# A graph network's adjacency build: blocks of 8 nodes for 16, one-hot rows made eight steps at a time, weights in three bf16 pieces, node ends beside the first hop

**Trace summary.** How to read it: one execution, slowest core, us unless ns; L and a number is a source line. 1 busy time by engine, 2 the same in 40 slices (tenths; PEclk the granted TensorE clock), 3 DMA queues, 4 the chain that set the end, 5 groups by cost and what they waited for, 6 DMA issues and landing times. The chain is left out here.

```text
span 6734.6 us, 78542 instructions
## 1 busy us (share of the span) xinstructions
PE 4694.9 (70%) x18462; PEld 2700.1 (40%) x18463; DVE 4130.7 (61%) x8100; ACT 2050.2 (30%) x3560; POOL 2483.9 (37%) x3086
## 2 busy tenths in 40 slices
PE   3999888799720377778467777766676766776675
PEld 1455444455410122224344444444444434444443
DVE  6998877500179999990355555555555554555556
ACT  0012222200122577761233233133333323333322
POOL 2000000000000000000277777647777746777772
PEclk9999999899855799999788888888888888888887
DMA  1012222377433111106477777547778746778782
GB/s 30 19 58 71 79 84 81 130 270 276 159 117 117 63 54 58 55 23 244 134 245 247 243 246 248 177 144 247 241 248 245 247 119 199 245 245 246 246 249 70
DMA packets 673434, 1097.40 MB, mean 163 GB/s; under 512 B 70232, under 2 KB 532802, under 8 KB 650578
## 3 DMA queue, kind: packets, MB, share of 16 engines
q1 hardware_dynamic: 592928, 929.20, 40.6%
q0 software_dynamic: 80432, 167.34, 10.0%
q10 hardware_dynamic: 2, 0.00, 0.0%
HBM read 699.10 MB, written 397.17 MB: 163 GB/s over the span
## 5 line engine op out<-in xcount | busy, mean ns | idle before, releaser
L1338 POOL DMA_INDIRECT gathered<-P,gather_idx x2352 | 2235.4, 950 | 627.5 <-issue 573.2
L1463 DVE TENSOR_TENSOR_SCAN running<-pen_rows,running,ps 128x512 f32<-128x512 bf16 x1170 | 1434.0, 1267 | 3.6 <-issue 0.5
L1510 ACT COPY run_rows<-ps 128x512 f32<-128x512 f32 x1176 | 631.0, 588 | 2121.2 <-PE ps L1350 2104.4
L1380 PE MATMUL ps<-span_counts,powers 128*128 128x448 f32 x2100 | 1034.4, 622 | 37.4 <-DVE update L1447 13.1
L1387 PE MATMUL ps<-ident,gathered 128*128 128x128 f32 x2352 | 430.6, 313 | 838.1 <-DMA gathered<-P,gather_idx 834.9
L986 PE MATMUL ps<-gat_share,gat_message 128*32 128x400 f32 x1600 | 563.0, 507 | 562.1 <-DVE gat_message L950 561.8
L1409 DVE COPY gather_idx<-src_cols 128x4 int32 (+1 forms) x600 | 117.8, 198 | 1330.5 <-PE ps L1387 1306.8
L361 PE MATMUL ps_windows<-cells_a,rows_a 128*128 128x400 f32 x1962 | 859.3, 520 | 0.0
L906 POOL PARTITION_ALL_REDUCE gat_best_all<-gat_best_all x1 | 0.4, 377 | 2159.3 <-issue 2159.3
L1387 PEld LDWEIGHTS ps<-ident,gathered 128*128 128x128 f32 x2352 | 304.3, 159 | 1219.4 <-DMA gathered<-P,gather_idx 1023.5
L1350 PE MATMUL ps<-ident,running 128*128 128x128 f32 x4704 | 737.4, 309 | 30.1 <-DVE running L1463 29.0
(11 more groups left out here) (282 smaller groups left out, 5343.5 us busy)
## 6 DMA issues: line engine op xcount, KB each, us to landing
extremes<-run_rows SPq DMA_DIRECT2D x588, 512.0 KB
pen_rows<-pens SPq DMA_DIRECT2D x294, 512.0 KB
ring<-AT SPq DMA_DIRECT2D x75, 1600.0 KB, 7.5
ring<-C SPq DMA_DIRECT2D x75, 1600.0 KB, 6.7
span_counts<-C SPq DMA_DIRECT2D x525, 224.0 KB, 4.4
C<-stage_c SPq DMA_DIRECT2D x25, 1600.0 KB, 7.1
AT<-stage_t SPq DMA_DIRECT2D x25, 1600.0 KB, 6.2
gathered<-P,gather_idx POOLq DMA_INDIRECT x2352
```

The costliest lines, as they stand in the source:

```text
L1338: pool.indirect_dma_start(out=got[:, u, q, :], out_offset=None, in_=st["P"], in_offset=bass.IndirectOffsetOnAxis(ap=idx[:, u, q:q + 1], ax ...
L1380: last = pe.matmul(ps[:, SUM + i, 0:SPAN], powers[:, u % 2, i, :], counts[:, u, :], start=start, stop=isinstance(turn, int) and turn == TU ...
L1463: last = dve.tensor_tensor_scan(run[:, u % 2, i, :], pen[:, half, i, u % 2 * EI:(u % 2 + 1) * EI], ps[:, IN + u % 2, :], start, ALU.add, op)
L1510: act.copy(rows[:, u, :, i, :], ps[:, BACK + 2 * (u % 2) + i, :].rearrange("p (q f) -> p q f", f=FEAT)).then_inc(s_rows.sem, 1)
```

**Old kernel.**

| | before |
|---|---|
| time, median of 3 (lowest to highest) | 6733.55 us (6732.44 to 6734.84) |
| profiled execution, span | 6734.6 us |
| TensorE matmul busy | 4694.9 us, 70% |
| VectorE busy | 4130.7 us, 61% |
| ScalarE busy | 2050.2 us, 30% |
| GpSimd busy | 2483.9 us, 37% |
| mean granted TensorE clock | 0.876 of full speed |

**Reference program.**

```python
def _spmm(edge_row, edge_col, edge_vals, emb):
    msgs = edge_vals[:, None] * emb[edge_col]
    return jax.ops.segment_sum(msgs, edge_row, num_segments=N_NODES)
acc = users_emb
emb = users_emb
for _ in range(HOP):              # HOP = 3
    emb = _spmm(edge_row, edge_col, edge_vals, emb)
    acc = acc + emb
return acc / (HOP + 1)
...
edge_index = jnp.stack([src, dst])
x = _layernorm(x + _L0_gnn_ref(x, src, dst, edge_weight), axis=-1)
x = _layernorm(x + _L1_gnn_ref(x, ..., edge_index), axis=-1)
x = _layernorm(x + _L2_gnn_ref(x, edge_index, ...), axis=-1)
x = _layernorm(x + _L3_gnn_ref(x, src, dst, ...), axis=-1)
```

**Patch.** Windows hold 8 nodes (200 cells), so there are 400 windows and 1,181 steps. Counts and weight sums of a window share one bank, of four in turn. VectorE makes the one-hots of eight steps with one instruction, all in bf16, and the weight is split into three bf16 pieces, each multiplied onto the one-hot rows; TensorE makes four bf16 products a step. The step tables are stored twice side by side, so that the broadcast operand has pairs of elements. The tile's turn is called one window later. The first stage gathers sources, destinations and weights with one transfer a group, and the node ends are found on VectorE and GpSimd during the first hop.

```diff
-WIN = 16
+WIN = 8
 CELLS = WIN * NT
...
+BANKS = 4
...
-        with nc.sbuf_tensor("steps", [P, 3, SG * P], FP32) as steps:
+        with nc.sbuf_tensor("steps", [P, 5, SG * P, 2], BF16) as steps:
...
-                pool.wait_ge(s_nidx, 1)
-                for g in range(NT):
-                    pool.indirect_dma_start(out=node_rows_i[:, g, :], out_offset=None, in_=io["dst_tiles"],
-                                            in_offset=bass.IndirectOffsetOnAxis(ap=node_tile_i[:, g:g + 1], axis=0)).then_inc(s_ngat, 16)
-
                 pool.wait_ge(s_sidx, 1)
                 for g in range(SG):
-                    for table, rows in ((io["src_tiles"], src_s), (io["dst_tiles"], dst_s), (io["wgt_tiles"], wgt_s)):
-                        pool.indirect_dma_start(out=rows[:, g, :], out_offset=None, in_=table,
-                                                in_offset=bass.IndirectOffsetOnAxis(ap=tile_of_i[:, g:g + 1], axis=0)).then_inc(s_sgat, 16)
+                    pool.indirect_dma_start(out=edges[:, g, :], out_offset=None, in_=io["edge_tiles"],
+                                            in_offset=bass.IndirectOffsetOnAxis(ap=tile_of_i[:, g:g + 1], axis=0)).then_inc(s_sgat, 16)
...
+                def twice(i, x):
+                    return dve.tensor_copy(pairs[:, i, :, :], x.unsqueeze(2).to_broadcast((P, SG * P, 2)))
+                dve.wait_ge(s_ev, len(fours))
+                link(twice(2, weight[:, :]))
+                link(dve.tensor_tensor(rest[:, :], weight[:, :], pairs[:, 2, :, 0], ALU.subtract))
+                link(twice(3, rest[:, :]))
+                link(dve.tensor_tensor(weight[:, :], rest[:, :], pairs[:, 3, :, 0], ALU.subtract))
+                link(twice(4, weight[:, :]))
...
-                def make(slot):
-                    def col(i):
-                        return now[:, i, slot:slot + 1]
-                    dve.tensor_scalar(cells_c[:, slot, :], st["cell_iota"][:, :], col(0), None, ALU.is_equal)
-                    dve.tensor_scalar(cells_a[:, slot, :], iota_f[:, :], col(0), None, ALU.is_equal)
-                    dve.tensor_scalar(rows_c[:, slot, :], st["cell_iota"][:, 0:P], col(1), None, ALU.is_equal)
-                    dve.tensor_scalar(rows_a[:, slot, :], iota_f[:, 0:P], col(1), col(2), ALU.is_equal, ALU.mult).then_inc(s_made, 1)
...
+                def counted(width):
+                    return iota[:, 0:width].rearrange("p (c two) -> p c two", two=2).unsqueeze(1).to_broadcast((P, BATCH, width // 2, 2))
+
+                def step(i, batch, width):
+                    return st["steps"][:, i, bass.ds(batch * BATCH, BATCH), :].unsqueeze(2).to_broadcast((P, BATCH, width // 2, 2))
...
+                def make(batch, part, first=False):
+                    slots = slice(part * BATCH, (part + 1) * BATCH)
+                    if not first:
+                        dve.wait_ge(s_used, batch - 1)
+                    dve.tensor_tensor(paired(rows[:, 0, slots, :]), counted(P), step(1, batch, P), ALU.is_equal).then_inc(s_rows, 1)
+                    dve.tensor_tensor(paired(cells[:, slots, :]), counted(CELLS), step(0, batch, CELLS), ALU.is_equal)
+                    dve.wait_ge(s_rows, batch + 1)
+                    for i in range(3):
+                        last = dve.tensor_tensor(paired(rows[:, 1 + i, slots, :]), paired(rows[:, 0, slots, :]), step(2 + i, batch, P), ALU.mult)
+                    last.then_inc(s_made, 1)
...
-                    pe.wait_ge(s_made, k + 1)
-                    at = pe.snap(half, min_val=0, max_val=512)
-                    pe.matmul(ps[:, bass.ds(at, CELLS)], rows_c[:, slot, :], cells_c[:, slot, :], start=False, stop=False, skip_group_check=True)
-                    pe.matmul(ps[:, bass.ds(at + SUMS, CELLS)], rows_a[:, slot, :], cells_a[:, slot, :],
-                              start=False, stop=False, skip_group_check=True).then_inc(s_used, 1)
+                def step(k, slot, batch):
+                    if slot % BATCH == 0:
+                        pe.wait_ge(s_made, batch + 1)
+                    at = pe.snap(bank, min_val=0, max_val=(BANKS - 1) * 512)
+                    pe.matmul(ps[:, bass.ds(at, CELLS)], rows[:, 0, slot, :], cells[:, slot, :], start=False, stop=False, skip_group_check=True)
+                    weighted = ps[:, bass.ds(at + CELLS, CELLS)]
+                    for i in range(3):
+                        last = pe.matmul(weighted, rows[:, 1 + i, slot, :], cells[:, slot, :], start=False, stop=False, skip_group_check=True)
+                    if slot % BATCH == BATCH - 1:
+                        last.then_inc(s_used, 1)
                     with pe.If_eq(ends_at, k + 1):
 
+                        w = pe.snap(window, min_val=0, max_val=NWIN - 1)
+                        pe.load(ends_at, st["ends_row"][0:1, bass.ds(w + 2, 1)])
                         mark(at, False).then_inc(s_win, 1)
                         pe.reg_add(window, window, 1)
-                        pe.reg_alu(half, half, 512, ALU.bitwise_xor)
+                        pe.reg_alu(bank, bank, 512, ALU.add)
+                        pe.reg_alu(bank, bank, (BANKS - 1) * 512, ALU.bitwise_and)
+                        pe.wait_ge(s_free, pe.snap(window, min_val=1, max_val=NWIN))
+                        mark(pe.snap(bank, min_val=0, max_val=(BANKS - 1) * 512), True)
                         pe.reg_add(left, left, -1)
                         with pe.If_eq(left, 0):
-                            transposes()
-                        w = pe.snap(window, min_val=1, max_val=NWIN)
-                        pe.load(ends_at, st["ends_row"][0:1, bass.ds(w + 1, 1)])
-                        pe.wait_ge(s_free, w * 2)
-                        mark(pe.snap(half, min_val=0, max_val=512), True)
+                            transposes(pe.snap(tile_no, min_val=0, max_val=NT - 1))
+                            pe.reg_add(tile_no, tile_no, 1)
+                            pe.reg_mov(left, PER)
...
-                pe.reg_mov(left, PER)
+                pe.reg_mov(left, PER + 1)
...
+def node_ends(nc, io, st, ctx):
...
+    def gpsimd(pool):
+        pool.iota(node_p1_i[:, :], pattern=[[P, NT]], base=1, channel_multiplier=1).then_inc(s_iota, 1)
+        pool.wait_ge(s_idx, 1)
+        for g in range(NT):
+            pool.indirect_dma_start(out=node_rows[:, g, :], out_offset=None, in_=io["dst_tiles"],
+                                    in_offset=bass.IndirectOffsetOnAxis(ap=node_tile_i[:, g:g + 1], axis=0)).then_inc(s_got, 16)
+
+    def vector(dve):
...
+        for g in range(NT):
+            link(dve.tensor_scalar(junk[:, :], last_f[:, :], node_p1[:, g:g + 1], 0.0, ALU.is_lt, ALU.add,
+                                   accum_out=node_tile[:, g:g + 1]))
+        dve.tensor_copy(node_tile_i[:, :], node_tile[:, :]).then_inc(s_idx, 1)
+        dve.wait_ge(s_got, 16 * NT)
+        for g in range(NT):
+            link(dve.tensor_scalar(junk[:, 0:P], node_rows[:, g, :], node_p1[:, g:g + 1], 0.0, ALU.is_lt, ALU.add,
+                                   accum_out=node_cnt[:, g:g + 1]))
...
-        spread(nc, st, st["AT"], x if hop == 0 else en, et)
+        if hop == 0:
+            with ExitStack() as ctx:
+                spread(nc, st, st["AT"], x, et, node_ends(nc, io, st, ctx))
+        else:
+            spread(nc, st, st["AT"], en, et)
```

More of the change, by code:

```diff
@@ L83, in windows_and_steps @@
         slo_f = sb("slo_f", [P, SG, P], FP32)
-        tabs = (key_f, slo_f, wgt_s)
+        weight = sb("step_weight", [P, SG * P], FP32)
+        rest = sb("step_weight_rest", [P, SG * P], FP32)
         dst_cur = sb("dst_cur", [P, EP // P], INT32)
@@ L89, in windows_and_steps @@
         zero_row = sb("zero_row", [1, P], FP32)
-        psT = [ctx.enter_context(nc.psum_tensor(f"psT{i}", [P, 512], FP32)) for i in range(2)]
+        psT = [ctx.enter_context(nc.psum_tensor(f"psT{i}", [P, 512], FP32)) for i in range(4)]
+        src_s, dst_s, wgt_s = edges[:, :, 0:P], edges[:, :, P:2 * P], edges[:, :, 2 * P:3 * P].bitcast(FP32)
+        pairs = st["steps"]
+        fours = [(g, min(4, SG - g)) for g in range(0, SG, 4)]
         s_const = sem("p0_const")
@@ L200, in _ @@
[L200 to L206, removed]
@@ L216, in _ @@
[L216 to L222, removed]
+                pe.wait_ge(s_const, 4)
+                pe.wait_ge(s_sgat, 16 * SG)
+                n = 0
+                for table, ready in ((wgt_s, None), (slo_f, s_slo), (key_f, s_key)):
+                    if ready is not None:
+                        pe.wait_ge(ready, 1)
+                    for g, count in fours:
+                        if n >= 4:
+                            pe.wait_ge(s_ev, n - 3)
+                        for q in range(count):
+                            last = pe.transpose(psT[n % 4][:, q * P:(q + 1) * P], table[:, g + q, :], st["ident"][:, :])
+                        last.then_inc(s_tr, 1)
+                        n += 1
@@ L224, in _ @@
             @block.scalar
             def _(act):
```

(105 more changed lines are left out.)

158 lines of the change are left out of this document (74 added, 84 removed).

**After the run.** Change in run time: +3.4%.

The kernel became slower: 6966.68 us (median of four runs, 6963.01 to 6971.15) against 6734.19 us, a ratio of 1.0344 with a 95% interval of 1.033 to 1.0359. That is 232 us more, where 268 us less were forecast and the range ended at 6,600 us.

What follows compares the result with a forecast made beforehand. TensorE was taken to pace the build, needing 970 us: 210 us saved there and near 58 us ahead of it, in all 268 us. Predicted 6,460 us, 8 in 10 between 6,310 and 6,600.

Steps and rivals of the forecast that it cites:

- I allow 0.42 us for weight loads and issue: Build: each of 1,181 steps, four bf16 products of 200 columns streaming in 0.34 us, was priced at 0.42 us: 496 us.
- 400 ends at 0.87 us: Build: each window's end adds 0.87 us on TensorE whatever the window's width, so 400 ends are 348 us.
- products and VectorE alone, neck and neck: Build before the change: TensorE (824 + 174 = 998 us) and VectorE run level, about 1,180 us with VectorE's waits.
- 125 us were expected: Build: the tiles' transposes, called one window later, keep about 125 of the 182 us that VectorE waited.
- nearly all at the turns: Build before the change: VectorE's 182 us of waiting for TensorE fall nearly all at the 25 tiles' transposes.
- the prediction's own form: Build after the change: TensorE's steps (496 us), ends (348 us) and kept transpose waits (125 us), 970 us needed.
- The way to slower that the prediction named: Build: 200-column products still take 0.17 us and tile waits stay 182 us; build 1,333 us, kernel 6,830 us; slower 0.05.
- 520 us were expected: Build: VectorE's 148 batches of 5,696 elements at twice the f32 rate for bf16 take 520 us.
- 58 expected: Ahead of the build: counts and gathers leave the path, less doubled copies and the split, saving near 58 us.
- the node ends are free beside the first hop: First hop: the work moved beside it from ahead of the build is hidden.

**Why the prediction was wrong.**

The main cause of the 232 us: TensorE's instruction stream (the register, branch and load instructions that its sequencer works off between the products), not the products, paces the build of the changed kernel, and blocks of 8 nodes double the number of window ends, where one PSUM bank is closed and the next opened, the dearest thing in that stream. Steps with an end (tiles' turns apart) went from 175 of 1.66 us to 375 of 2.00 us, 459 us more, against 179 us won in the plain steps and 53 us ahead of the build. Two experiments show that the stream is the pace: two register instructions more in each of the 1,181 steps made the kernel 240.8 us slower, 0.102 us apiece and nothing hidden, while leaving out half the products made it no faster (a span of 6972.4 us against 6963.9 us).

Point by point:

- The step that failed first: "I allow 0.42 us for weight loads and issue". The price of a step was read from how long its products stream, 0.34 us for four of 200 columns. A plain step takes 0.64 us in the median, since two address computations, one sum and one jump take 0.62 us of the stream. At 0.68 us in the mean, the loop's own jumps included, 1,181 steps are 804 us instead of 496 us. In the kernel before, much the same four instructions ran beside 0.84 us of products, so the profile's pace did not show them; the change shortened the products below them (at the lower clock, where they take 0.67 us, to about their length).
- The step that failed second: "400 ends at 0.87 us", the time that a window's end adds to a step. It adds 2.00 - 0.68 = 1.32 us here, 528 us instead of 348 us. The 0.87 us read from the kernel before was what was left after the products still queued had covered part of the end's work: there the stream needs 2.32 us for a step with an end, and its lead over the products covers 0.66 us of them; in the changed kernel it needs 2.02 us, and 0.02 us are covered. With two more register instructions a step, the kernel before shows this cover shrink to 0.23 us: its plain steps grew by 0.04 us, its steps with an end by 0.59 us. The prediction held that products and VectorE alone, neck and neck, set the pace of that kernel; at its window ends the stream did.
- The tiles' turns (25 transposes after a tile's last window) were near: a step with one takes 8.08 us, 6.08 us more than a step with an end, and 24 of them are 146 us where 125 us were expected, as the rest of the 182 us that VectorE waited for TensorE in the kernel before. These were not nearly all at the turns, as was read: 128 us of them were. By the prediction's own form the build is then 804 + 528 + 146 = 1,478 us, and 1,476 us were measured.
- The way to slower that the prediction named, weight loads setting the pace of the shorter products, would have made 6,830 us, 137 us too few, and it is not what happened: with half the products, and so half their weight loads, left out the build was no shorter.
- The low granted clock is not the cause either. In the mean of the build it fell from 0.98 to 0.60 of full speed (its two levels are 1.2 and 2.4 GHz), while TensorE waited 162 us for its own stream ahead of the steps' first products. A wide product of zeros added to each step brought it to 0.90, and the kernel took 6963.64 us instead of 6966.68 us; and the changed kernel's own plain steps take 0.66 us at the upper level and 0.68 us at the lower.
- Right: bf16 one-hots eight steps at a time took VectorE 527 us where 520 us were expected, but VectorE then waits 958.6 us, so nothing of it reached the end. Right too: the build starts 52.7 us earlier (58 expected), and the node ends are free beside the first hop; put into a block of their own they cost 92.7 us.

What the change could have been follows from the same reading. With windows of 16 nodes and all the rest kept, a step's products are 0.67 us long again and cover its stream, the ends halve, and the kernel took 6588.55 us; with three small cuts in the register instructions and closing products 6474.99 us, 0.9604 of the kernel before (0.9588 to 0.9621).

The same account explains why steps with an end take 2.17 us with windows of 16 and took 1.66 us in the kernel before. The stream needs the same for them, 2.31 and 2.32 us in the mean; but beside products of 0.67 us a plain step's stream of 0.62 us gains hardly any lead, so 0.14 us of an end are covered and not 0.66 us.

Not settled: how much the low clock costs in the build. It shows mainly in the tiles' turns, at 1.4 us each (below), so that some 35 us are an estimate of the most that 25 of them can give back.

**What to carry to other kernels.**

In a loop whose addresses and branches are computed at run time, add up the engine's register, branch and load instructions from the trace (here 0.1 us for a register instruction, 0.27 us for a jump and 0.36 us for a load, from one to the next) and set them beside the data work of one turn: the larger is the pace. Shortening the data work below the stream's time gains nothing more, and splitting the work finer multiplies the stream. A price read from a profile in which two things overlap is the price net of the cover: ask what covered it before it is multiplied by a new count. The cover of a rare, dear item (here the window's end) is the lead that the stream has gained in the cheap ones before it.

**What the runs showed of the hardware.**

- A register instruction on TensorE's sequencer costs 0.10 us, by two tests at different places (240.8 us for 2,362, 161.4 us for 1,600). The Trainium skill, "Perfetto Trace Analysis", section "Sequencer Loop", says that a sequencer pushes engine instructions into a queue and that a control instruction starts executing in its microcode. The trace agrees: the four control instructions of a step follow one another for 0.62 us, and where products are longer than that they queue, as in the kernel before, where a plain step's first product starts in the mean 0.24 us after the stream has come to that step's test for the window's end; in the changed kernel it starts 0.25 us ahead of it.
- A busy share of matmul says little of the pace. TensorE's matmul was busy for 1103 of 1477 us of the build, and half the products could go without any gain. The Trainium skill, "Perfetto Trace Analysis", section "Identifying the Most-Contended Engine", says that the busy share of matmul is not a good measure of how close TensorE is to its roofline. No run here measures the roofline; what they add is that this share does not tell the pace either.
- The granted clock of the build fell where TensorE's products became shorter than its stream (0.98 to 0.60) and rose with columns alone (0.90 with the wide product). What it cost shows mainly in the tiles' turns: from the start of the first of 25 transposes to that of the last it was 5.37 us at the lower level (six turns of the changed kernel) and 3.99 us at the upper (24 turns of the kernel before).
